# The LoRA-A product of the down projection from two block products for the second token group

## The diff under test

For B and half kh = 0, one product with T3 takes the place of two, with B11 and T1. For kh = 1, the weights with B22 become minus the sum of both halves: the slot takes two loads, and VectorE forms the sum with its sign turned before ScalarE copies the high part. So t for B is computed with its sign turned; the tail weights of B are negated too, and the mask of B has its sign turned back.

```diff
-TD_QUADS = {("A", 0): ("P1",), ("A", 1): ("P2",), ("B", 0): ("P1", "P5"), ("B", 1): ("P3",)}
+TD_QUADS = {("A", 0): ("P1",), ("A", 1): ("P2",), ("B", 0): ("P7",), ("B", 1): ("P3",)}
+
+
+def summed(key):
+
+    return key[0] == "td" and key[2:4] == ("B", 1)
+
+
+def negated(key):
+
+    return summed(key) or key[0] == "tdt" and key[2] == "B"
...
                 elif key[0] == "td":
                     _, _, x, kh, g = key
-                    part(0, 5 * FR, ads_d[2 * u + GRP[x], 2 * kh + window[0] // 5, :, g].rearrange("p b n -> p (b n)"))
+                    for at, half_of_k in enumerate((kh, 0) if summed(key) else (kh,)):
+                        part(at * 5 * FR, 5 * FR,
+                             ads_d[2 * u + GRP[x], 2 * half_of_k + window[0] // 5, :, g].rearrange("p b n -> p (b n)"))
...
                 key, slot = DOWN[i], i % RING
-                act.wait_ge(s_rld[slot], DLOAD[i])
+                if negated(key):
+                    act.wait_ge(s_rneg, NEGATED[key])
+                else:
+                    act.wait_ge(s_rld[slot], DLOAD[i])
...
+            def unit_neg(i):
+                slot = i % RING
+                dve.wait_ge(s_rld[slot], DLOAD[i])
+                x, y = rraw[slot][:, 0:5 * FR], rraw[slot][:, 5 * FR:10 * FR]
+                if summed(DOWN[i]):
+                    V.scalar_tensor_tensor(x, x, -1.0, y, ALU.mult, ALU.subtract).then_inc(s_rneg, 1)
+                else:
+                    V.tensor_scalar(x[:, 0:4 * FR], x[:, 0:4 * FR], -1.0, None, ALU.mult).then_inc(s_rneg, 1)
...
-                    V.tensor_tensor(by_batch(eraw[2 * x + 1][FR:P, :]), by_batch(tdx[x][0:FR, :]), lora_mask(slice(0, FR)),
+                    V.tensor_tensor(by_batch(eraw[2 * x + 1][FR:P, :]), by_batch(tdx[x][0:FR, :]), lora_mask(slice(0, FR), (CMASK, CNEG)[x]),
                                     ALU.mult).then_inc(s_tde, 1)
...
+                if i + AHEAD + 1 < len(DOWN) and negated(DOWN[i + AHEAD + 1]):
+                    unit_neg(i + AHEAD + 1)
                 if i + AHEAD < len(DOWN):
                     unit_lo(i + AHEAD)
```

More of the change, by code:

```diff
@@ L218, in down_loads @@
     for i, key in enumerate(DOWN):
-        count[i % RING] += 3 if key[0] == "tail" else len(runs(WINDOW[key[1] % 8])) if key[0] == "m" else 1
+        count[i % RING] += 3 if key[0] == "tail" else len(runs(WINDOW[key[1] % 8])) if key[0] == "m" else 1 + summed(key)
         at.append(16 * count[i % RING])
@@ L224 @@
 DLOAD = down_loads()
+NEGATED = {key: n + 1 for n, key in enumerate(k for k in DOWN if negated(k))}
 ENTRY = 20
@@ L308, in piece @@
     return n if n < FT - 1 else n - 1
-CAB, CPH, CPOS, CMASK, CAL, CBE, CNAL = 0, 64, 128, 136, 140, 141, 142
-NC_ = 143
+CAB, CPH, CPOS, CMASK, CAL, CBE, CNAL, CNEG = 0, 64, 128, 136, 140, 141, 142, 143
+NC_ = 143 + BG
 MAGIC = 12582912.0
@@ L353, in build @@
         cst = place("cst", 0, [NC_])
-        idx = place("idx", 576, [B], I32)
-        W0 = 704
+        idx = place("idx", 608, [B], I32)
+        W0 = 736
         whi = place("whi", W0, [3, KB], F32R)
@@ L514, in build @@
         s_rhi = sem("s_rhi")
+        s_rneg = sem("s_rneg")
         s_rlo = sem("s_rlo")
@@ L1878, in by_batch, with lora_mask @@
                 return x.rearrange("p (n b) -> p n b", b=BG)
-            def lora_mask(rows):
-                return cst[rows, CMASK:CMASK + BG].unsqueeze(1).broadcast_to([rows.stop - rows.start, T // BG, BG])
+            def lora_mask(rows, col=CMASK):
+                return cst[rows, col:col + BG].unsqueeze(1).broadcast_to([rows.stop - rows.start, T // BG, BG])
             def t_mask(u, x):
@@ L2219, in constants @@
     cst[:, CMASK:CMASK + BG] = 0.5 * (p[:, None] // RANK % BG == np.arange(BG)[None, :])
+    cst[:, CNEG:CNEG + BG] = -cst[:, CMASK:CMASK + BG]
     cst[:, CAL] = np.where(p < NS, 2.0, 0.0)
```

## What the kernel has to compute

```python
def lora_add(base, inp, A, B):
    Ab = A[layer_idx][lora_indices]
    Bb = B[layer_idx][lora_indices]
    t = jnp.einsum('bri,bni->bnr', Ab, inp)
    return base + jnp.einsum('bor,bnr->bno', Bb, t) * SCALE
gate = lora_add(jnp.einsum('bnh,fh->bnf', x, W_gate), x, A_gate, B_gate)
up = lora_add(jnp.einsum('bnh,fh->bnf', x, W_up), x, A_up, B_up)
act = jax.nn.silu(gate) * up
down = lora_add(jnp.einsum('bnf,hf->bnh', act, W_down), act, A_down, B_down)
```

## The kernel as it stood

| what | value |
|---|---|
| median of three runs | 1669.42 us (1669.34 to 1669.98) |
| span of the profiled execution | 1666.9 us |
| TensorE matmul (PE) busy | 1590.5 us, 95% of the span |
| TensorE weight load (PEld) busy | 1360.9 us, 82% |
| VectorE (DVE) busy | 1134.7 us, 68% |
| ScalarE (ACT) busy | 631.0 us, 38% |
| HBM over the span | 239 GB/s |

### One profiled run, no edit

The page is one execution under the profiler, slowest core; times in us unless marked ns, Lnnn a source line. Parts: engine busy times, 40 slices in busy tenths (PEclk is TensorE's granted clock), DMA queues, the critical chain, the costliest instruction groups (busy, mean ns, idle before and its releaser), DMA issues.

```text
span 1666.9 us, 21987 instructions
## 1 busy us (share of the span) xinstructions
PE 1590.5 (95%) x8064; PEld 1360.9 (82%) x8064; DVE 1134.7 (68%) x1604; ACT 631.0 (38%) x828; POOL 243.8 (15%) x373
## 2 busy tenths in 40 slices
PE   2998999999999999899999999998999999899999
PEld 2988888888888888788888888886788887688887
DVE  6444497777777776887777777776676575667565
ACT  2211253333333333453333333334454344454342
POOL 5100013433532000000000000000111111112011
PEclk9999999999999999999999999999999999899999
DMA  8998647787788545445555555547688579588584
GB/s 305 365 336 325 241 146 233 239 239 217 201 209 216 154 149 189 168 127 177 177 178 177 177 177 159 183 127 269 224 298 273 175 264 353 181 293 281 160 286 145
DMA packets 206766, 366.24 MB, mean 220 GB/s; under 512 B 30435, under 2 KB 94755, under 8 KB 206115
## 3 DMA queue, kind: packets, MB, share of 16 engines
q1 hardware_dynamic: 174722, 297.65, 54.6%
q0 software_dynamic: 29760, 66.93, 13.3%
q10 hardware_dynamic: 2176, 0.26, 0.1%
HBM read 284.97 MB, written 113.54 MB: 239 GB/s over the span
## 4 chain that ended last, share of the span: by engine, by line
PE 72%; DMA 14%; DVE 7%; SPq 3%; issue 3%; ACT 1%; POOL 0%; DVEq 0%; ACTq 0%
PE ps L1057 65%; PE ps L1042 6%; DMA wd_sums<-sw 4%; DMA raw<-wgu 3%; DMA tt<-k_pad 2%; SPq L875 2%; DMA k_pad<-ksb 1%; DVE up L1953 1%; DVE alo L1795 1%; DMA rraw<-wd_sums 1%; DMA raw<-a_gu_sel 1%; DMA rraw<-wd 1%; DMA c21raw<-x_keep 1%; ACT xhi L1296 1%; DVE up L1795 1%
## 5 line engine op out<-in xcount | busy, mean ns | idle before, releaser
L1057 PE MATMUL ps<-xhi,whi 128*128 128x512 f32 (+1 forms) x1080 | 419.4, 388 | 12.3 <-DVE xlo L1795 6.3
L1057 PE MATMUL ps<-xlo,whi 128*128 128x512 f32 (+1 forms) x1080 | 418.6, 388 | 0.0
L1057 PE MATMUL ps<-xhi,wlo 128*128 128x512 f32 (+1 forms) x1080 | 417.4, 386 | 0.0
L1057 PE MATMUL ps<-ahi,rhi 128*128 128x512 f32 (+1 forms) x760 | 270.5, 367 | 15.0 <-DVE res L2011 4.8
L1057 PE MATMUL ps<-alo,rhi 128*128 128x512 f32 (+1 forms) x760 | 270.1, 366 | 0.0
L1057 PEld LDWEIGHTS ps<-xhi,whi 128*128 128x128 f32 x1080 | 205.4, 190 | 52.0 <-DVE xlo L1795 6.6
L1057 PEld LDWEIGHTS ps<-xhi,wlo 128*128 128x128 f32 x1080 | 205.3, 190 | 41.2
L1057 PEld LDWEIGHTS ps<-xlo,whi 128*128 128x128 f32 x1080 | 205.6, 190 | 37.0
L1057 PE MATMUL ps<-ahi,rlo 128*128 128x512 f32 x560 | 220.8, 394 | 0.0
L1296 ACT ACTIVATE rhi<-rraw 128x640 fp32r<-128x640 f32 (+2 forms) x168 | 110.0, 664 | 203.2 <-DMA rraw<-wd_sums 72.8
L1795 DVE TENSOR_TENSOR rlo<-rraw,rhi 128x640 fp32r<-128x640 f32 x128 | 104.4, 823 | 118.8 <-ACT rhi L1296 118.3
(11 more groups left out here) (183 smaller groups left out, 2167.7 us busy)
## 6 DMA issues: line engine op xcount, KB each, us to landing
raw<-wgu SPq DMA_DIRECT2D x84, 512.0 KB, 5.5
tt<-k_pad SPq DMA_DIRECT2D x64, 512.0 KB, 8.4
araw<-act_sums SPq DMA_DIRECT2D x104, 256.0 KB, 5.4
loraw<-bgu_sel SPq DMA_DIRECT2D x84, 256.0 KB, 5.4
act_keep<-up SPq DMA_DIRECT2D x42, 512.0 KB, 3.9
araw<-act_keep SPq DMA_DIRECT2D x78, 256.0 KB, 5.3
res<-y_first POOLq DMA_DIRECT2D x64, 256.0 KB, 5.2
rraw<-wd_sums SPq DMA_DIRECT2D x48, 320.0 KB, 3.4
```

Source lines behind the costliest of these rows:

```text
L1057: return nc.tensor.matmul(out, w, x, start=start, stop=stop, skip_group_check=True)
```

## Expected

TensorE was taken to set the pace where the change acts. Cutting 80 matmuls at 0.12 us saves 9.6 us, down to 1659.8 us; 1.7 us of stalls make it 1661.5 us, between 1658.8 and 1666.5 us.

## Timing with the edit

The kernel now needs 0.71% less time.

The changed kernel takes 1657.78 us (median of four runs, 1656.77 to 1660.3) against 1669.38 us for the kernel before beside it (1667.64 to 1669.98): 11.6 us less, a ratio of 0.9929 with a 95% interval of 0.9916 to 0.9942.

A forecast was written before the change was run, and what follows sets the result against it.

The forecast's parts named there:

- This term of the forecast: Half-0 LoRA-A units of B: 80 matmuls fewer on TensorE, 0.12 us each, save 9.6 us, down to 1659.8 us.
- 1.7 us for stalls: LoRA-A units: VectorE waits for loads with no slack, so short TensorE stalls in some of four steps, together 1.7 us.
- The way to a slower end: 7.6 us landings in all four steps: 2.8 us stall plus 1.4 us lower clock each, 16.8 us, 1676.6 us; slower 0.06.
- The forecast's count, with no slack: Last LoRA-A unit of step 1: landing, negation and split make 5.7 us, against about 5.8 us until TensorE needs it.
- The range: Whole kernel's time: between 1658.8 and 1666.5 us, with 1661.5 us likeliest.
- The sum without stalls: Whole kernel: the 9.6 us saving alone, before any stall is charged, gives 1659.8 us.

## Review

### Why the prediction was right in its direction and wrong in its size

**The main cause.** The change takes 80 matmuls of 256 columns out of a queue of TensorE that has no gaps there. They start 0.12 us apart, so they are worth 80 x 0.12 = 9.6 us, and that is what came: the LoRA-A units that lose them (half 0 of B, two units in each of steps 1, 4, 9 and 12 of the down projection's 16) went from 4.80 to 2.39 us a step, 4 x 2.40 = 9.6 us. With the cut of the matmuls alone these steps took 33.48, 42.80, 33.48 and 42.93 us, against 33.48, 42.75, 33.48 and 43.29 us after the whole change; with the loads, sums and signs alone they stayed at 35.88, 45.27, 35.88 and 45.24 us, as before it (35.88, 45.22, 35.88 and 45.05 us). This term of the forecast was right.

The Trainium skill, page "TensorE: Matmul & The Clock Gate", section "Back-to-back issue gap", gives 262 cycles at 2.4 GHz as the isolated gap of a matmul of 256 columns; that is 0.109 us, and 80 of them would be 8.7 us, an estimate. The trace has 0.12 us, and the unit times bear out the trace.

**The step that failed: 1.7 us for stalls.** A unit is one block product or one LoRA-A group, and its weights pass through a ring of six slots. With the change VectorE has to have the second load of one LoRA-A unit, and form its sum with the sign turned, before it splits the weights of the unit ahead of it (forms their low part), and TensorE can wait for that split. The forecast gave the landing of the load, the sum and the split 5.7 us and had 5.8 us for them, so no slack, and it charged 1.7 us. Of the 3.7 us between the forecast of 1661.5 us and the 1657.78 us measured, 1.7 us are this term. It measured 0 us: in both traces of the changed kernel TensorE has no idle time at these four places. The order was read rightly, and the loads do hold VectorE up, by 1.7 to 2.0 us in each of the four steps. The sizes on both sides were wrong.

The landing was put at 4.7 us, the median of a row for every transfer that touches the gathered LoRA-A weights. Half of these 64 transfers are gathers that fill that buffer long before, at 363 to 519 us. The view of DMA issues of the kernel before tells them apart (count, KB each, median us to landing):

```profile
a_down_sel<-ad POOLq DMA_DIRECT2D x32, 160.0 KB, 6.0
rraw<-a_down_sel SPq DMA_DIRECT2D x32, 160.0 KB, 2.8
```

The loads into the ring, the only ones that the change adds to, land in 2.8 us at the median, before the change, and in 3.0 us after it.

The room was counted for the last LoRA-A unit of step 1 as one block product of 3.4 us and two units of 1.2 us, 3.4 + 2.4 = 5.8 us. The load goes out when the unit six places earlier is done, and block product P5 lies in between as well: 3.4 + 2.4 + 3.4 = 9.2 us. The tighter place is one unit earlier, where the split of block product P7 stands behind the first sum and 1.2 + 3.4 + 2.4 = 7.0 us are left. (That split covers 128x640 and takes 0.82 us, not the 0.49 us of the forecast.)

The first trace of the changed kernel has 6.8 us there from the issue of the first load to the start of the product. Until the sum starts, 3.8, 3.7, 5.3 and 3.5 us go by in the four steps, and the sum and the split take 1.2 us more. That leaves 1.8, 1.9, 0.3 and 2.1 us. In step 9 the 5.8 us of the forecast would not have been enough; there it is the longer room that keeps TensorE busy.

The kernel with the loads, sums and signs alone, at a ratio of 1.0003 (0.9986 to 1.002), does not decide this, since TensorE comes to the place 2.4 us later in it. One wait of 0.49 us did come elsewhere, in units behind the last product of step 12, where the first trace of the changed kernel lost 0.64 us. The second trace does not have it, and whether the added work on VectorE made it is not shown.

**The way to a slower end** named landings of 7.6 us in all four steps, each a wait of 2.8 us. The 7.6 us were those of a gather; the longest load into the ring took 7.1 us, before and after, and none at these places took more than 4.9 us in the first trace of the changed kernel. The path itself is real. With VectorE held up by another 3 us ahead of each sum, TensorE waited 1.31, 1.17, 2.48 and 1.19 us at just this place, about the delay less the slack, and the kernel lost its whole gain (ratio 1.0006 to the kernel before). The forecast's count, with no slack, would have had 3 us in each. It also priced six matmuls at the lower clock behind each wait; here nine ran so behind the wait of 2.48 us (granted clock 0.67 over that product) and none behind the three of 1.2 to 1.3 us.

**The range.** The sum without stalls was 1659.8 us, and a low end of 1658.8 us left 1.0 us under it. The 1657.78 us measured lie 2.0 us under it, so striking the stalls alone would not have brought the forecast to the measured time. The traces put these 2.0 us into step 8, the first of the second token group, which the change does not touch: 38.90 us before and 36.94 us after. Further traces had 38.71 and 37.02 us without the change and 39.10 us with it, so scatter of an unchanged kernel covers them. TensorE waited no less in step 8 of the first trace after (9.4 us) than in that before (9.0 us). The difference lies in the matmuls that ran at the lower clock behind the waits: 25 of 0.6 us and more before and 13 after, with a granted clock of 0.82 and 0.91 over the step.

Timed again, the changed kernel had a ratio of 0.9954 (0.9932 to 0.9977), and the cut alone 0.9958 (0.9941 to 0.9975); 9.6 us is 0.9943. The forecast of 1661.5 us is 0.9953, so these ratios alone would not tell it from the sum without stalls; the traces do. The 11.6 us first measured are thus 9.6 us of the change and, as far as the traces can tell, 2 us of chance. Why step 8 falls out shorter or longer in one execution was not settled.

### What to carry to other kernels

Where TensorE has no gaps, price a cut by the start-to-start time of the matmuls removed (0.12 us for 256 columns here), not by the length that the profile shows for one (0.28 us). Before charging a stall for a load in a ring of slots, list the units between the event that issues it and the one that needs it, by name: one product left out (3.4 us) helped to turn a slack into a stall here. Before taking a landing time from a row by tile, see which transfers the row covers: 4.7 us here mixed gathers of 6.0 us with loads of 2.8 us. A run that puts the old matmuls back also gives the old slack back, so it cannot show that the new work is free where the slack is small. Let the range reach as far as an unchanged kernel scatters, which the stretches with waits and a lowered clock show: step 8 alone moved by 2 us between executions of the same kernel.

### What was not expected of the hardware

In two of six passes through steps 4 and 12 of the kernel before, TensorE's clock fell without any idle time: steps of 46.76 and 46.90 us instead of 45.05 to 45.26 us. It happened in P5, right behind the two units for the rest of the LoRA-A rows, where matmuls of 64 and 128 rows take turns. From the timeline of TensorE in step 4 of the third trace of the kernel before:

```profile
1285.07 0.38 PE L1057 MATMUL ps<-ehi,rhi 64*128 64x256 f32 x1
1285.29 0.28 PE L1057 MATMUL ps<-elo,rhi 64*128 64x256 f32 x1
1285.49 0.39 PE L1057 MATMUL ps<-ehi,rhi 128*128 128x256 f32 x1
...
1286.77 0.63 PE L1057 MATMUL ps<-alo,rhi 128*128 128x512 f32 x1
1287.20 0.63 PE L1057 MATMUL ps<-ahi,rlo 128*128 128x512 f32 x1
...
1290.58 0.39 PE L1057 MATMUL ps<-ahi,rlo 128*128 128x512 f32 x1
1290.81 0.40 PE L1057 MATMUL ps<-ahi,rhi 128*128 128x512 f32 x1
```

And two windows of the same trace, 5 us from the start of P5 in step 4 and in step 12:

```profile
1286.35:1291.35 5.00, 5.00 (x16) 3.98 (x16) 2.29 (x4) 2.28 (x5) 0.00 (x0) 0.66 0.63 217
...
1542.03:1547.03 5.00, 5.00 (x29) 4.39 (x29) 2.93 (x5) 3.43 (x6) 0.00 (x0) 1.00 0.69 237
```

The 256-column matmuls of these units start 0.20 to 0.23 us apart instead of 0.12 us. Behind them nine matmuls of P5 run at 0.43 us from start to start instead of 0.23 us. For 512 columns that fits the lower of the clock's two levels, 1.2 GHz, and the granted clock is 0.66 over the 5 us; in step 12 of the same execution it is 1.00. It was not seen in the ten passes of the other traces, and no run tells whether the change has a part in that.
